# A distance attention reordered at both ends, and a cross attention with its leftover keys in one tile

### Which function is being tuned?

```python
# first: 16 heads, 64 channels each for Q, K, V and a gate G
d = sqrt(max(q2[:, None] + k2[None, :] - 2 * Q @ K.T, 0))
W = (1e-4 + d) ** -2
W = W / (1e-4 + W.sum(-1, keepdims=True))
y = concat(G * (W @ V)) @ W_out + b_out
# fifth: 16 heads of 8 channels, queries from x, keys and values from the 6404 context tokens
attn = softmax(where(mask == 0, -1e20, Q @ K.T) / sqrt(128))
y = (attn @ V) @ Wo.T + bo
```

### What does the change do?

It makes no difference to the other stages. In the distance stage:

- The block that loaded x and the four fixed matrices is gone. SP issues x, four small constants, then (after x has landed) `bv`, the second pair's weights, `wout` and the fixed matrices; ACT issues the first pair's weights. PE waits for x and those weights, then for the four constants; DVE waits for `bv` before the first V, PE for the rest before the first projection.
- Query norms are made and split ahead of the key norms, in all bodies, and the turns of the buffers follow: q, k, q2, k2, sum.
- In body 0 V and G come behind the distances.
- Pair 0's roots go by quarters of the keys: 8 operations of 128x2048.
- Pair 7: ACT takes the reciprocal of pair 6 ahead of the second roots, then finishes head 0, then head 1, whose last exponential is cut in two; POOL multiplies pair 6's reciprocal and gate before it adds for pair 7. PE takes values and sums head by head and query half by query half; the last two chunks of head 1 are summed by PE itself. ACT reads the sums from PSUM.

In the cross stage the last chunk's four blocks (4 keys each) share one tile: four score matmuls of 32 columns write 32 partitions each, and the values of that chunk use 32 rows each. A pass has 201 blocks in 67 units. The host writes the leftover keys four times into the last chunk.

```diff
-        made = ["q", "k", "k2", "q2"] if b < PAIRS else []
+        made = ["q", "k", "q2", "k2"] if b < PAIRS else []
+        dist = [("d", c, h) for c in range(NT) for h in range(2)] if b < PAIRS else []
+        vg = ["v", "g"] if b < PAIRS else []
+        return made + (["sum"] if b >= 2 else []) + (dist + vg if b == 0 else vg + dist)
...
+                sp.dma_start(x[:, :], w["xT"]).then_inc(s_x, 16)
+                for to, of in ((bias[:, :, :], "dbias"), (selq[:, :], "selq"), (selk[:, :], "selk"), (rows[:, :], "drows")):
                     sp.dma_start(to, w[of]).then_inc(s_const, 16)
+                sp.wait_ge(s_x, 16)
+                sp.dma_start(bv[:, :], w["bv"]).then_inc(s_bv, 16)
                 sp.dma_start(wp[:, 1, :], w["wpair"][1]).then_inc(s_w[1], 16)
+                sp.dma_start(wout[:, :, :], w["wout"]).then_inc(s_late, 16)
+                for to, of in fixed:
+                    sp.dma_start(to, w[of]).then_inc(s_late, 16)
...
+                act.dma_start(wp[:, 0, :], w["wpair"][0]).then_inc(s_w[0], 16)
...
                 def norms(b):
+                    at = room(b, "q2")
+                    pe.wait_ge(s_sq, 2 * b + 1)
+                    for h in range(2):
+                        last = pe.matmul(PS[0:D0, at + h, :], selq[:, :], half(sq[:, 0, :], h), start=True, stop=True)
+                    last.then_inc(s_made, 1)
                     at = room(b, "k2")
                     pe.wait_ge(s_sq, 2 * b + 2)
...
+                def closing():
+                    projection(LAST - 1)
+                    for c in range(PIECE):
+                        values(LAST, c)
+                    at = room(LAST + 2, "sum")
+                    pe.wait_ge(s_exp, nth(LAST, 0, 1))
+                    last_values(0, range(PIECE, NT))
+                    pe.wait_ge(s_end, PIECE)
+                    for h in range(2):
+                        last_sums(0, at, h)
+                    pe.wait_ge(s_exp, nth(LAST, 1, 1))
+                    last_values(1, range(PIECE, PIECE + HALFPIECE))
+                    pe.wait_ge(s_exp, nth(LAST, 1, 1) + 1)
+                    for h in range(2):
+                        last_sums(1, at, h)
+                    last_values(1, range(PIECE + HALFPIECE, NT))
+                    for h in range(2):
+                        pe.wait_ge(s_h, LAST + 1 + h)
+                        of = pe.matmul(PS[:, Y + h, :], wout[:, LAST, :], half(H, h), start=False, stop=True,
+                                       skip_group_check=True)
...
+                    for j in range(4 if p == 0 else 0):
+                        act.wait_ge(s_taken, TURN[0, ("d", (j + 1) * HALFPIECE - 1, 1)] + 1)
+                        for s in range(2):
+                            act.activation(quarter(0, s, j), quarter(0, s, j), ACT.Sqrt).then_inc(s_root, 1)
...
-    BLOCKS = 4 * NC
+    FULL = KEYS // P
+    BLOCKS = 4 * FULL + 1
...
+                        for j in range(4):
+                            pair, s = j // 2, 64 * (j % 2)
+                            last = pe.matmul(PS[32 * j:32 * j + 32, 3 * (at % 2) + k, :],
+                                             K[s:s + ROWS, 2 * (g % 2) + pair, c * P:c * P + 32],
+                                             Q[s:s + ROWS, 2 * g + pair, qh * HALF:(qh + 1) * HALF], start=True, stop=True,
+                                             skip_group_check=True)
...
+                        at, keys = (ps * BLOCKS + 4 * c + j, slice(0, P)) if c < FULL else (
+                            ps * BLOCKS + 4 * c, slice(32 * j, 32 * j + 32))
```

More of the change, by code:

```diff
@@ L136, in distance_attention @@
         H = n.sb("H", [P, T])
-        s_const, s_set = n.sem("const"), n.sem("set")
+        s_x, s_const, s_bv, s_late, s_set = (n.sem(k) for k in ("x", "const", "bv", "late", "set"))
         s_w = [n.sem("w0"), n.sem("w1")]
@@ L191, in norms @@
                                          start=True, stop=True, skip_group_check=True)
[L192 to L195, removed]
                     last.then_inc(s_made, 1)
@@ L243, in sums, with last_values @@
                     last.then_inc(s_made, 1)
+                def last_values(s, chunks):
+                    for h in range(2):
+                        for c in chunks:
+                            last = pe.matmul(PS[D0 * s:D0 * s + D0, 4 + h, :], V[:, LAST % 3, c, D0 * s:D0 * s + D0],
+                                             D[:, LAST % 2, s, c, h * HALF:(h + 1) * HALF], start=False, stop=(c == NT - 1),
+                                             skip_group_check=True)
+                        if s and NT - 1 in chunks:
+                            last.then_inc(s_pv, 1)
@@ new lines, in last_sums @@
+                def last_sums(s, at, h):
+                    of = [wsum[:, s, :]] if s == 0 else [D[:, LAST % 2, s, c, :] for c in (NT - 2, NT - 1)] + [wsum[:, s, :]]
+                    for i, e in enumerate(of):
+                        if s and h == 0 and i == 2:
+                            pe.wait_ge(s_end, PIECE + HALFPIECE)
+                        last = pe.matmul(PS[D0 * s:D0 * s + D0, at + h, :], ones[:, :], half(e, h), start=(i == 0),
+                                         stop=(i == len(of) - 1), skip_group_check=True)
+                    if s:
+                        last.then_inc(s_tot, 1)
@@ L276, in _ @@
                             distances(b, c, h)
-                sums(LAST)
-                projection(LAST)
+                    if b == 0:
+                        project_vg(b)
+                closing()
             @block.vector
@@ L360, in finish @@
                         dve.wait_ge(s_add, added(LAST, 0, 1) - 1 + (PIECE - 1) * (s + 1))
-                        for c in range(PIECE, NT):
+                        for c in range(PIECE, NT if s == 0 else PIECE + HALFPIECE):
                             if c > PIECE:
@@ L417, in by_head, with log, power @@
                                 inverse(p - 1, 1)
+                def log(p, s, i):
+                    act.wait_ge(s_root, rooted(p, s, i))
+                    act.activation(piece(p, s, i), piece(p, s, i), ACT.Ln, bias=eps[:, 0:1]).then_inc(s_log, 1)
+                def power(of, p, s, i):
+                    act.wait_ge(s_log, nth(p, s, i))
+                    act.activation(of, of, ACT.Exp, scale=-2.0).then_inc(s_exp, 1)
                 def by_piece(p):
@@ L441, in _ @@
                 by_piece(LAST)
-                for step in range(2):
-                    inverse(LAST, step)
+                at = slot(LAST + 2, "sum")
+                for h in range(2):
+                    act.wait_ge(s_tot, h + 1)
+                    if h == 0:
+                        act.wait_ge(s_h, LAST)
+                    act.activation(half(rec, h), PS[:, at + h, :], ACT.Ln, bias=eps[:, 0:1]).then_inc(s_rl, 1)
+                    act.wait_ge(s_rl, LAST + 1 + h)
+                    act.activation(half(rec, h), half(rec, h), ACT.Exp, scale=-1.0).then_inc(s_rec, 1)
             @block.gpsimd
```

142 lines of the change are left out of this document (73 added, 69 removed).

### What did one profiled run look like?

The page is one execution under the profiler, slowest core; times in us unless marked ns, Lnnn a source line. Parts: engine busy times, 40 slices in busy tenths (PEclk is TensorE's granted clock), DMA queues, the critical chain, the costliest instruction groups (busy, mean ns, idle before and its releaser), DMA issues. The chain is left out here.

```text
span 2419.1 us, 30487 instructions
## 1 busy us (share of the span) xinstructions
PE 2226.4 (92%) x12198; PEld 774.0 (32%) x12198; DVE 953.6 (39%) x1490; ACT 1636.6 (68%) x1296; POOL 476.0 (20%) x254
## 2 busy tenths in 40 slices
PE   6899999789989987999899999999999977999898
PEld 2333333234446642222211111111111122222466
DVE  5766776325541156666211111110111115886111
ACT  1999999623332223555599999999999964566433
POOL 0567777201000024666300000000000000000000
PEclk9899999889999998999999999999999996999999
DMA  1000000046544002000100010010000000000010
GB/s 43 5 9 5 5 1 1 0 158 215 193 148 187 26 0 71 1 1 1 21 26 1 1 43 1 1 43 1 1 1 1 1 1 9 1 1 1 21 35 26
DMA packets 29134, 79.01 MB, mean 33 GB/s; under 512 B 3600, under 2 KB 18976, under 8 KB 26928
## 3 DMA queue, kind: packets, MB, share of 16 engines
q1 hardware_dynamic: 15176, 30.98, 4.2%
q0 software_dynamic: 4384, 29.56, 3.5%
q10 hardware_dynamic: 9448, 16.70, 1.9%
HBM read 71.68 MB, written 5.59 MB: 32 GB/s over the span
## 5 line engine op out<-in xcount | busy, mean ns | idle before, releaser
L1790 ACT ACTIVATE crat_E<-banks 128x1536 f32<-128x1536 f32 x544 | 749.4, 1461 | 19.2 <-PE banks L1690 5.2
L1706 PE MATMUL banks<-crat_E,crat_vst 128*32 128x512 f32 x3264 | 435.4, 606 | 0.2 <-ACT crat_E L1790 0.2
L1690 PE MATMUL banks<-crat_Q,mid_arena 52*128 52x512 bf16 x1632 | 328.9, 385 | 21.3 <-ACT crat_E L1790 17.0
L1817 DVE COPY crat_vst<-all_crossV 128x96 f32<-128x96 f32 x136 | 34.3, 253 | 639.2 <-PE banks L1706 639.0
L462 POOL TENSOR_TENSOR dist_wsum<-dist_wsum,dist_D 128x1024 f32<-128x1024 f32 x88 | 208.0, 2363 | 7.8
L1421 ACT ACTIVATE rotat_E<-banks 128x1024 f32<-128x1024 f32 x128 | 124.0, 1021 | 116.4 <-PE banks L1305 116.2
L1690 PEld LDWEIGHTS banks<-crat_Q,mid_arena 52*128 52x128 bf16 x1632 | 60.3, 94 | 441.3 <-ACT crat_E L1790 315.2
L344 DVE TENSOR_SCALAR dist_D<-banks,dist_k 128x512 f32<-128x512 f32 x256 | 178.5, 746 | 52.0 <-PE banks L217 52.0
L1487 DVE TENSOR_REDUCE rotat_mx<-banks 128x1 f32<-128x512 f32 x256 | 163.2, 685 | 70.2 <-PE banks L1276 69.0
L1421 ACT ACTIVATE lastat_E<-banks 128x1024 f32<-128x1024 f32 x128 | 123.9, 1020 | 87.2 <-PE banks L1297 87.2
L1487 DVE TENSOR_REDUCE lastat_mx<-banks 128x1 f32<-128x512 f32 x256 | 163.3, 685 | 37.9 <-PE banks L1276 36.0
(11 more groups left out here) (256 smaller groups left out, 2787.0 us busy)
## 6 DMA issues: line engine op xcount, KB each, us to landing
mlp_M<-in_mask POOLq DMA_DIRECT2D x28, 800.5 KB
mid_arena<-cross_k SPq DMA_DIRECT2D x42, 204.0 KB
moe_W<-in_experts SPq DMA_DIRECT2D x16, 512.0 KB, 3.5
mid_arena<-in_rot_tables ACTq DMA_DIRECT2D x8, 1024.0 KB, 19.3
mlp_C<-in_ctx SPq DMA_DIRECT2D x17, 384.0 KB, 4.6
cross_k<-mlp_kp ACTq DMA_DIRECT2D x17, 288.0 KB, 2.4
mlp_row<-in_mask POOLq DMA_DIRECT2D x1, 3202.0 KB, 12.5
mlp_M<-in_mask POOLq DMA_DIRECT2D x1, 3202.0 KB
```

What stands on the lines that cost most here:

```text
L1690: last = pe.matmul(PS[:, 3 * (at % 2) + k, :], K[s:s + ROWS, 2 * (g % 2) + pair, c * P:(c + 1) * P], Q[s:s + ROWS, 2 * g + pair, qh * HALF ...
L1706: last = pe.matmul(PS[32 * j:32 * j + 32, 6 + ps % 2, :], vst[:, (ps * STEPS + c // 3) % 3, c % 3, j, :], E[:, at // 3 % NE, at % 3, :], s ...
L1790: act.activation(flat(E[:, at % NE, :, :]), flat(PS[:, 3 * (at % 2):3 * (at % 2) + 3, :]), ACT.Exp, scale=CROSS_SCALE).then_inc(s_e, 1)
```

### How fast was the old version?

| | us |
|---|---|
| median of 3 runs (lowest, highest) | 2423.93 (2423.44, 2425.89) |
| the profiled execution's own time | 2420.78 |
| its span, first to last instruction | 2419.1 |
| busy: PE, ACT, DVE, POOL | 2226.4, 1636.6, 953.6, 476.0 |
| first matmul of the distance stage | 13.84 |
| first instruction of the layer norm behind it | 475.26 |
| exponentials of the cross stage, first start to last start | 1207.1 to 1970.1 |

### Did it help?

New time over old: 0.9933, so faster.

The changed kernel takes **2406.34 us**, the median of five runs (2405.06 to 2413.43), against 2423.44 us of the kernel before, run on the same chip (2420.92 to 2425.89): a ratio of 0.9933, 95% interval 0.992 to 0.9947, 17.1 us less. The forecast was 2406.0. The total was right; its terms came out near the forecast at the start and in the bodies, and wrong in the cross stage, by an amount that other stages happened to make up.

What follows compares the result with a forecast made beforehand. The prediction took PE to bound most of the distance stage and ACT the cross stage. Its terms, -8.5 - 7.0 + 6.1 + 5.0 - 2.5 - 10.2 = -17.1 us, gave 2406.8 from the median 2423.93; forecast 2406.0, range 2397 to 2415.

Steps and rivals of the forecast that it cites:

- Loads: Kernel start: first matmul waits only for x and the first pair's weights, landing at 5.3 us; 8.5 us gained.
- Bodies 0 and 1: Distance stage: query norms first, and distances before values in body 0; 7 us gained together, bounds 5 and 11.
- body 0's 3.8: Distance stage, body 0: gain of 3.8 us from query norms first and distances before values and gates.
- Bodies 2 to 7: Distance stage: PE waits 1.0 us before row sums, +6.1 us in all; clock falls in four of six bodies, +5.0.
- rival 1: Bodies 2 to 7: no clock fall, or no pause either; 2394 to 2400 us, chance 0.27.
- Last pair: End of the distance stage: last pair's work one head at a time; gain 2.5 us, bounds 0 and 4.
- Cross stage: ACT is the bound; 8 passes lose one unit of 1.405 us each, 11.2 us; net -10.2 us.
- rival 2: Cross stage: narrow tile's two more 0.84 us switches and longer scores idle ACT 1.4 us per pass; 2417 us, chance 0.08.

Runs made afterwards that it cites:

- loads_waited: The changed kernel, but TensorE's first matmul waits for all the loads of the beginning; 2417.7 us.
- first_values_early: The changed kernel with values and gates ahead of the distances in body 0 too, as before the change; 2407.7 us.
- sums_later_but_last: As sums_later, but in the last body the row sums stay ahead of the third and fourth chunk of values; 2394.07 us.
- closing_old: The changed kernel with the last pair's sums, inverse and output for both heads together in an extra body, as before the change; 2419.95 us.
- sums_later: The changed kernel with the row sums behind the third and fourth chunk of values from body 2 on; 2400.17 us.

### Why was the prediction right, and where it was wrong?

- **Loads.** Landing of x and weights was taken as 5.3, it was 5.58. Right; loads_waited shows that all of such a delay reaches pair 7.
- **Bodies 0 and 1.** -7.1 for -7.0, but not for all of my reasons, and the agreement is partly luck: with the same code in these bodies the other kernels took 81.2 to 83.4 us (83.30 here), so -7.0 to -9.2. TensorE did begin body 0's distances at 1.2 GHz, 17.54 to about 27, and the gain of moving values and gates, counted in body 0's 3.8, does not show in first_values_early. What remains is the query norms' place, which was not tried by itself; that it gives the 7 us is argued, not shown.
- **Bodies 2 to 7.** +11.0 for +11.1, and the mechanism is shown: a 0.74 us wait (forecast 1.0) behind the key norms, the fall behind it in five bodies of six (forecast four), 1.71 us each (forecast 1.66). Six waits of 0.80 are 4.8 us for 6.1, and four falls more than before 6.8 for 5.0: two misses that offset each other. This is the term on which the forecast stood; without it rival 1 would have come, which is what sums_later_but_last does: 2394.07, in its 2394 to 2400.
- **Last pair.** -3.2 for -2.5. The layer norm's 1.6 to 1.8 us were missing: I ended the sum where the stage ends and did not ask at which clock the next one begins.
- **Cross stage.** The step that failed. "In the cross stage ACT is the bound", with one unit at 1.405 us, counted a mean as a price. (The five extras of a pass below are the sums of the pass before and the next pass's queries.) The prediction's own rows had the sign: a unit with a chunk took TensorE 1.52 us, more than the 1.405 at which ScalarE was priced as the only bound. The mean is made of exponentials 1.35 us apart where ScalarE is free, and others 1.53 to 1.59 apart where TensorE is not through. Per pass TensorE has 67 scores of 0.54, 51 chunks of 0.99 and 5 extras of 1.05 us (starts in the timeline above): 91.9 us of 94.4; ScalarE 67 x 1.349 = 90.4. Both share the bound. The unit removed was scores without a chunk, in which TensorE caught up; the 51 chunks stayed. It gave 0.8 us a pass in place of 1.405. Together with 1.3 us more in the stage's first units and 1.0 at its end (the last exponential to the copy, 2.18 us for 1.18), that is -5.05 + 1.0, some -4 for -10.2.
- **The narrow tile** (rival 2). Its loss is there in part, its mechanism hardly: the cross stage gave back some 6 of the forecast 10.2 us, but the exponential behind the four 32-column matmuls comes 0.1 to 0.2 us late per pass, where the rival had 1.4. The 0.84 us of the earlier trace rows, by which it priced a switch, is idle time of the weight loads while TensorE works on the values, and PE's matmuls follow one another there without a gap (1302.87 + 1.06 to 1303.86 above); it shows no switch. The Trainium skill (TensorEngine Tiling (Array Packing), Key Properties) has it that a change of tiling mode drains TensorE; no run here shows such a drain by itself. PE's timeline has no gap ahead of the narrow matmuls, which begin at 1956.26, before the two full ones from 1955.94 end. What ScalarE mostly waits for is the full chunks.
- **The total.** Of the 6.1 us missing in the cross stage, 0.7 came from the closing, 1.8 from the layer norm and 3.3, by accident, from the last stage, whose code did not change and which took 446.6 to 452.2 us in the runs with the full cross stage (its mean granted clock is 0.93 in the changed kernel, 0.92 in the kernel before and in closing_old, the longest); the stage between lost 1.0. So the profiled execution fell 15.7 us where 17.1 were forecast, and the median met it (the medians lie 2.7 us above the profiled execution before, 1.3 after). The total was right because these nearly cancelled.

### What carries over to other kernels?

A mean time per operation is a price only where its engine alone is the bound: before an operation is removed at that price, add up the work of the next engine over the same period, and see which kind of period goes. When two products change places in a ring of buffers, whoever takes the buffer next inherits the slower reader; put work that needs no buffer in front of it, as the two chunks of values did here for 12 us. And price a short wait with the clock behind it: here the wait cost 0.8 us and the clock 1.7.

### What did the runs show of the hardware that I had not expected?

- Behind sixteen two-column records and a wait of 0.74 us TensorE went from 2.4 to 1.2 GHz in most bodies and not in others with the same code (body 2: 51.20 or 52.91 us); what decides between them stays open. In sums_later, with the same records and without the wait, it fell in none of these bodies.
- Stages that no edit touched changed their length by up to 8 us from kernel to kernel, and the longer ones had more time at the low clock: 722 to 730 us between layer norm and cross stage, with 24 us at 0.50 in the longest. Why the clock fell there was not settled. A gain of that size needs the stage's own rows; the total doesn't show it.
- Values over 32 rows take as long as values over 128: a chunk of each takes 1.06 us on PE's timeline of the changed kernel:

```profile
1392.84 1.06 PE L1805 MATMUL banks<-crat_E,crat_vst 32*32 32x512 f32 x8
1393.84 0.60 PE L1780 MATMUL banks<-crat_Q,mid_arena 52*128 52x512 bf16 x3
1394.37 1.07 PE L1805 MATMUL banks<-crat_E,crat_vst 128*32 128x512 f32 x8
```
